# Head rows of keys and queries as contiguous DRAM rows, time mixing and experts in one block, four result copies on ScalarE

**Profile.** The page is one execution under the profiler, slowest core; times in us unless marked ns, Lnnn a source line. Parts: engine busy times, 40 slices in busy tenths (PEclk is TensorE's granted clock), DMA queues, the critical chain, the costliest instruction groups (busy, mean ns, idle before and its releaser), DMA issues. The chain is left out here.

```text
span 940.1 us, 18101 instructions
## 1 busy us (share of the span) xinstructions
PE 834.2 (89%) x6672; PEld 532.6 (57%) x6672; DVE 690.1 (73%) x1027; ACT 519.2 (55%) x951; POOL 362.4 (39%) x294
## 2 busy tenths in 40 slices
PE   4979799999999999989999999996688959999994
PEld 3843233333333333333587887985576647888883
DVE  5769699999999999991265665579985755444376
ACT  4320488778787877877642324436582414555442
POOL 5330244535644644577012000007856740343300
PEclk9975699999999999999999998997965979999998
DMA  5535211111111111000093000001042231333252
GB/s 198 202 119 218 96 42 49 48 53 51 49 58 58 55 52 52 18 15 20 21 284 4 1 1 12 1 1 55 5 192 80 82 73 36 112 106 109 86 173 68
DMA packets 58631, 69.44 MB, mean 74 GB/s; under 512 B 24016, under 2 KB 45648, under 8 KB 58160
## 3 DMA queue, kind: packets, MB, share of 16 engines
q1 hardware_dynamic: 54415, 57.75, 20.4%
q0 software_dynamic: 3408, 9.38, 2.8%
q10 hardware_dynamic: 721, 1.15, 0.4%
HBM read 39.53 MB, written 26.62 MB: 70 GB/s over the span
## 5 line engine op out<-in xcount | busy, mean ns | idle before, releaser
L668 ACT ACTIVATE probs_t<-psum 128x512 f32<-128x512 f32 x512 | 271.9, 601 | 119.6 <-PE psum L768 117.0
L682 DVE TENSOR_REDUCE row_max<-psum 128x1 f32<-128x1024 f32 x256 | 298.8, 1215 | 16.4 <-PE psum L752 16.2
L609 POOL TENSOR_TENSOR lut_sum<-lut_sum,lut_tmp 128x1072 f32<-128x1072 f32 x60 | 151.0, 2516 | 177.2 <-DVE lut_tmp L707 176.5
L752 PE MATMUL psum<-KS,QS 48*128 48x512 f32 x512 | 186.6, 472 | 24.8 <-DVE row_max L682 20.4
L768 PE MATMUL psum<-QS,KS 50*128 50x512 f32 x512 | 197.7, 462 | 1.0 <-ACT probs_t L668 0.9
L768 PEld LDWEIGHTS psum<-QS,KS 50*128 50x128 f32 x512 | 83.5, 187 | 137.7 <-ACT probs_t L668 133.9
L780 PE MATMUL psum<-probs_t,VS 128*32 128x512 f32 x1024 | 141.5, 611 | 8.2 <-ACT o_sb L550 8.2
L752 PEld LDWEIGHTS psum<-KS,QS 48*128 48x128 f32 x512 | 82.1, 200 | 79.2 <-DVE row_max L682 68.4
L2226 POOL DMA_INDIRECT y_rows<-y_slot,ids x39 | 37.5, 962 | 84.7 <-ACT y_slot L2283 84.7
L707 DVE TENSOR_SCALAR lut_tmp<-lut_idx,lut 128x1072 f32<-128x1072 int32 x60 | 48.2, 805 | 10.1 <-POOL lut_sum L609 10.1
L780 PEld LDWEIGHTS psum<-probs_t,VS 128*32 128x32 f32 x1024 | 23.9, 108 | 45.2 <-ACT probs_t L668 34.3
(11 more groups left out here) (299 smaller groups left out, 1834.2 us busy)
## 6 DMA issues: line engine op xcount, KB each, us to landing
KS<-k_rows SPq DMA_DIRECT2D x31, 192.0 KB
QS<-q_rows SPq DMA_DIRECT2D x31, 192.0 KB
x_rows<-zero_rows SPq DMA_DIRECT2D x1, 4992.0 KB, 18.1
x_slot<-x_rows SPq DMA_DIRECT2D x39, 128.0 KB, 2.1
m_raw<-experts_w SPq DMA_DIRECT2D x2, 2432.0 KB, 12.3
q_rows<-part SPq DMA_DIRECT2D x8, 512.0 KB, 4.8
y_token<-y_rows SPq DMA_DIRECT2D x8, 512.0 KB, 7.8
x_tok<-x SPq DMA_DIRECT2D x4, 512.0 KB, 7.5
```

What stands on the lines that cost most here:

```text
L609: nc.gpsimd.tensor_tensor(wsum[:, c % 2, :], wsum[:, c % 2, :], wtmp[:, slot % 2, :], ALU.add).then_inc(lut_add, 1)
L668: nc.scalar.activation(pt[:, k % NPT, :], ring(k)[:], ACT.Exp, scale=float(E) ** -0.5).then_inc(p_ready, 1)
L682: nc.vector.tensor_reduce(mx[:, n % 2, col:col + 1], m.psum[:, 2 * (k % 2):2 * (k % 2) + 2, :], AX_XY, ALU.max).then_inc(max_done, 1)
L752: mm = nc.tensor.matmul(MX[k % 2][h][:], QS[n % NQK][rows(g, NROW), st * P:(st + 1) * P], KS[n % NQK][rows(g, NROW), h * BLK:(h + 1) * BLK ...
```

**Timings so far.**

| what | value |
|---|---|
| median of three runs | 942.49 us (940.9 to 944.89) |
| time of the profiled execution, its span | 941.96 us, 940.1 us |
| PE busy | 834.2 us (89%) |
| VectorE (DVE) busy | 690.1 us (73%) |
| ScalarE (ACT) busy | 519.2 us (55%) |
| GpSimd (POOL) busy | 362.4 us (39%) |
| loads of K and of Q rows, each | 32 of 192 KB |
| attention, first score product to last | 58.7 to 457 us |
| result copies to `s_tok` on VectorE | 8 of about 0.68 us, 754.5 to 763.4 us |

**Reference program.**

```python
xn = layernorm(x)
q, k = rope(xn @ W_Q.T), rope(xn @ W_K.T); v = xn @ W_V.T
s = softmax(q k^T / 16) v @ W_O.T                 # layer 0: attention
x = x + s * silu(swiglu_ffn(xn))                  # layer 0: ffn, weights looked up in a table of 16
xn = layernorm(x)
s = y(r, w, k, v) @ Wout                          # layer 1: time mixing, state = (1 - w) * state + k v^T
g = silu(shared_expert(xn) + top2_of_8_experts(xn))
x = x + s * g
```

**Patch.** It touches two places. First, `q_rows` and `k_rows` get another order of dimensions in DRAM, so that the 48 rows a load reads follow one another at one stride; key features are interleaved in the weights to match, so keys get a cosine table of their own (one more input load, 512 KB). Second, the bodies of the time-mixing block become functions that the expert block calls first on each engine, so the two blocks are one; the first four of the eight copies of `wout` results move from VectorE to ScalarE, and the last two splits of expert weights on VectorE move behind the first splits of the expert stage's tokens.

```diff
-        m.q_rows = nc.dram_tensor("q_rows", (len(Q_SLOTS), 2, HEADS, HALF, T), F32, kind="Internal").ap()
-        m.k_rows = nc.dram_tensor("k_rows", (len(K_SLOTS), KV * HD, T), F32, kind="Internal").ap()
+        m.q_rows = nc.dram_tensor("q_rows", (HEADS * HALF, 2, len(Q_SLOTS), T), F32, kind="Internal").ap()
+        m.k_rows = nc.dram_tensor("k_rows", (KV * HD, len(K_SLOTS), T), F32, kind="Internal").ap()
...
-            queue.dma_start(m.KS[q][rows, :].bitcast(F32), m.k_rows[:, kv * HD:(kv + 1) * HD, seq]
-                         ).then_inc(m.qk_in[q], 16)
+            queue.dma_start(m.KS[q][rows, :].bitcast(F32),
+                            m.k_rows[kv * HD:(kv + 1) * HD, :, seq].rearrange("r s t -> (r s) t")).then_inc(m.qk_in[q], 16)
             queue.dma_start(m.QS[q][rows, :].bitcast(F32),
-                         m.q_rows[:, :, kv * G + g, :, seq].rearrange("s u d t -> (s u) d t")).then_inc(m.qk_in[q], 16)
+                            m.q_rows[(kv * G + g) * HALF:(kv * G + g + 1) * HALF, :, :, seq]
+                            .rearrange("d u s t -> (d u s) t")).then_inc(m.qk_in[q], 16)
...
-                    dst = m.q_rows[Q_AT[i], u, :, :, cols].rearrange("s h d t -> (h d) s t")
+                    dst = m.q_rows[:, u, Q_AT[i], cols]
                 else:
-                    dst = m.k_rows[K_AT[i], :, cols].rearrange("s r t -> r s t")
+                    dst = m.k_rows[:, K_AT[i], cols]
...
-        nc.vector.tensor_tensor(prod[:, 4, :], bank[6][:], cos[:, pos], ALU.mult).then_inc(prod_k, 1)
+        nc.vector.tensor_tensor(prod[:, 4, :], bank[6][:], cosk[:, pos], ALU.mult).then_inc(prod_k, 1)
...
+        sp.dma_start(cosk[:], a["cosk"]).then_inc(tab_in, 16)
...
-    with nc.Block() as block:
-        @block.sync
-        def _(sp):
+    def mix_sync(sp):
...
+        def keep_result(i):
+            act.wait_ge(so_ps, i + 1)
+            nc.scalar.activation(m.s[:, 2 * i:2 * i + 2, :], bank[4 + i].rearrange("p (n e) -> p n e", n=2),
+                                 ACT.Copy).then_inc(so_done_act, 1)
...
         high_w(4)
         high_w(5)
+        keep_result(0)
+        keep_result(1)
         take_y(act, NCH - 1)
+        keep_result(2)
+        keep_result(3)
         high_w(6)
         high_w(7)
...
             m.once_normed(dve, 0)
-            for n in range(0, NT, 2):
-                dve.wait_ge(so_ps, n // 2 + 1)
-                nc.vector.tensor_copy(m.s[:, n:n + 2, :], bank[4 + n // 2 % 4].rearrange("p (n e) -> p n e", n=2)
-                                      ).then_inc(so_done, 1)
-                if n % 4 == 2:
-                    low_w(4 + n // 4)
+        low_w(dve, 4)
+        for i in range(4, NT // 2):
+            dve.wait_ge(so_ps, i + 1)
+            nc.vector.tensor_copy(m.s[:, 2 * i:2 * i + 2, :], bank[i].rearrange("p (n e) -> p n e", n=2))
+            if i == 5:
+                low_w(dve, 5)
...
             for i in range(4, NT // 2):
-                pe.wait_ge(so_done, i - 3)
+            pe.wait_ge(so_done_act, i - 3)
                 out_product(i)
...
         @block.vector
         def _(dve):
+            m.mix_vector(dve)
...
             low_x(0)
+            m.low_w(dve, NE - 2)
+            m.low_w(dve, NE - 1)
```

More of the change, by code:

```diff
@@ L136, in qkv_stage @@
     cos = at("cos", [P, S], F32, b); b += S * 4
+    cosk = at("cosk", [P, S], F32, b); b += S * 4
     sin = at("sin", [P, S], F32, b); b += S * 4
@@ L240, in rope @@
         if tb == 0:
-            dve.wait_ge(tab_in, 48)
+            dve.wait_ge(tab_in, 64)
         if tb >= 1:
@@ L1757, in time_mix_stage @@
     names = ("mask_in", "a_zero", "lev_take", "ad_put", "kt_ps", "kt_done", "u_ps", "st_done", "ty_ps", "tyh_done", "tyl_done",
-             "so_ps", "so_done")
-    (mask_in, a_zero, m.lev_take, ad_put, kt_ps, kt_done, u_ps, st_done, ty_ps, tyh_done, tyl_done, so_ps, so_done) = (
+             "so_ps", "so_done_act")
+    (mask_in, a_zero, m.lev_take, ad_put, kt_ps, kt_done, u_ps, st_done, ty_ps, tyh_done, tyl_done, so_ps, so_done_act) = (
         sem(n) for n in names)
@@ new lines, in mix_sync @@
+    def mix_sync(sp):
+        sp.dma_start(masks[:], a["masks"]).then_inc(mask_in, 16)
+        sp.dma_start(diag[:], a["diag"]).then_inc(mask_in, 16)
+        sp.dma_start(m.raw[:, SHARED], a["experts_w"][:, SHARED]).then_inc(shared_in, 16)
+        sp.wait_ge(lev_ps, (SMALL + 1) * NCH)
+        sp.wait_ge(r_back, NH * NCH)
+        for i in range(2):
+            c = slice(i * NE * EW // 2, (i + 1) * NE * EW // 2)
+            sp.dma_start(m.raw[:, c], a["experts_w"][:, c]).then_inc(raw_in, 16)
+        sp.wait_ge(raw_in, 32)
@@ new lines, in mix_gpsimd @@
+    def mix_gpsimd(pool):
+        nc.gpsimd.memset(heads[:], 0.0).then_inc(heads_ready, 1)
+        pool.wait_ge(heads_ready, 1)
+        for h in range(NH):
+            nc.gpsimd.memset(heads[h * LD:(h + 1) * LD, h:h + 1], 1.0).then_inc(heads_ready, 1)
+            pool.wait_ge(heads_ready, 2 + h)
+        for g in range(KC, NCH):
+            m.zero_odd(pool, g)
+        for g in range(KC, NCH):
+            m.pair_decays(pool, 1, g)
+            m.scale_k(pool, 1, g)
+        for s in HALVES[1:]:
+            for g in range(NCH):
+                m.pair_decays(pool, s, g)
+            for g in range(NCH):
+                m.scale_k(pool, s, g)
+        for n in range(NT):
+            m.send_rows(pool, n)
@@ new lines, in take_y, with mix_scalar, high_w @@
+    def take_y(act, g):
+        act.wait_ge(ty_ps, g + 1)
+        bb, ct = divmod(g, KC)
+        nc.scalar.activation(yh[:, ct, bb * S:(bb + 1) * S], m.psum[:, 2 * (g % 2):2 * (g % 2) + 2, :]
+                             .rearrange("p b c -> p (b c)"), ACT.Copy).then_inc(tyh_done, 1)
+    def mix_scalar(act):
+        def keep_result(i):
+            act.wait_ge(so_ps, i + 1)
+            nc.scalar.activation(m.s[:, 2 * i:2 * i + 2, :], bank[4 + i].rearrange("p (n e) -> p n e", n=2),
+                                 ACT.Copy).then_inc(so_done_act, 1)
+        def high_w(i):
+            e = ORDER[i]
+            nc.scalar.activation(m.wh[:, expert(e)], m.raw[:, expert(e)], ACT.Copy).then_inc(m.w_hi, 1)
+        for g in range(NCH):
+            for h in range(NH):
+                other = slice((1 - h) * LD, (2 - h) * LD)
+                nc.scalar.activation(R2[g][other, h, :], m.ident1[other, 0:1].broadcast_to([LD, S]), ACT.Copy,
+                                     scale=0.0).then_inc(r2_zero, 1)
+        for g in range(NCH):
+            act.wait_ge(r_done, NCH + g + 1)
+            for h in range(NH):
+                rows = slice(h * LD, (h + 1) * LD)
+                nc.scalar.activation(R2[g][rows, h, :], group(m.R, g)[rows, :], ACT.Copy).then_inc(r2_in, 1)
+        m.show_totals(act, 4)
+        m.show_totals(act, 8)
+        for g in range(NCH):
+            act.wait_ge(lev_ps, 2 * ((g + 2) % NCH + 1))
+            nc.scalar.activation(A[g][:].rearrange("p n t -> p (n t)"), m.ident1[:, 0:1].broadcast_to([P, NS * CH]),
+                                 ACT.Copy, scale=0.0).then_inc(a_zero, 1)
+        m.show_totals(act, 16)
+        for g in range(NCH):
+            act.wait_ge(r_done, SMALL * NCH + g + 1)
+            for h in range(NH):
+                rows = slice(h * LD, (h + 1) * LD)
+                nc.scalar.activation(group(m.R, g)[rows, :], R2[g][rows, h, :], ACT.Copy).then_inc(r_back, 1)
+        for g in range(NCH):
+            act.wait_ge(a_zero, g + 1)
+            act.wait_ge(lev_take, SMALL * NCH + g + 1)
+            for q in range(4):
+                r = slice(QB * q, QB * (q + 1))
+                nc.scalar.activation(A[g][r, :, r], AD[g][r, :, :], ACT.Copy).then_inc(ad_put, 1)
+        for g in range(NCH):
+            act.wait_ge(kt_ps, g + 1)
+            if g >= 2:
+                act.wait_ge(u_ps, g - 1)
+            nc.scalar.activation(kT[g % 2][:], m.psum[:, 4:6, :].rearrange("p b (n c) -> p (b n) c", c=P),
+                                 ACT.Copy).then_inc(kt_done, 1)
+            if g == 1:
+                act.wait_ge(shared_in, 16)
+                act.wait_ge(ad_put, 4 * NCH)
+                act.wait_ge(k_done, (NL - 1) * NCH)
+                nc.scalar.activation(m.wh[:, SHARED], m.raw[:, SHARED], ACT.Copy).then_inc(m.e_wh, 1)
+            if g >= 2:
+                take_y(act, g - 2)
+            if g == 2:
+                act.wait_ge(raw_in, 32)
+                high_w(0)
+                high_w(1)
+        high_w(2)
+        high_w(3)
+        take_y(act, NCH - 2)
+        high_w(4)
+        high_w(5)
+        keep_result(0)
+        keep_result(1)
+        take_y(act, NCH - 1)
+        keep_result(2)
+        keep_result(3)
+        high_w(6)
+        high_w(7)
@@ new lines, in low_w, with low_y @@
+    def low_w(dve, i):
+        e = ORDER[i]
+        dve.wait_ge(m.w_hi, i + 1)
+        nc.vector.tensor_tensor(m.wl[:, expert(e)], m.raw[:, expert(e)], m.wh[:, expert(e)],
+                                ALU.subtract).then_inc(m.w_lo, 1)
```

(257 more changed lines are left out.)

259 lines of the change are left out of this document (removed).

**Outcome.** Change in run time: -2.6%.

| | before | after |
|---|---|---|
| median | 943.69 us (4 runs, 940.9 to 946.47) | 919.95 us (4 runs, 918.13 to 920.28) |
| profiled execution, its span | 941.96, 940.1 us | 920.28, 918.5 us |
| TensorE (PE) busy | 834.2 us | 833.5 us |
| VectorE busy | 690.1 us | 687.9 us |
| first, last row-maximum product starts | 58.7, 418.3 us | 54.2, 406.6 us |

The ratio of after to before is 0.9744, with a 95% interval of 0.9711 to 0.9778. The engines do the same work in the same busy time; what went is idle time, and it went in two places.

The account below looks back on a forecast made before the run. The prediction held that the change acts where TensorE stands still, so time removed there mostly reaches the end. Its terms, 3.5 + 6 + 9.5 = 19 us, gave 923.5 us, range 915 to 933.

Parts of the forecast that it names:

- K and Q loads use only a few of the 16 DMA engines: Start of attention: DMA busy 0.27 at 103 GB/s because of outer dimensions 3 and 6; 48 evenly spaced rows should use all.
- 3.5 us at the start: Start of attention: first K and Q pair lands before projections end, removing PE's 4.1 us wait for Q rows; counted 3.5 us.
- the deduction: Start of attention: first V copies still gate the second maximum, so 3.5 us were counted of the 4.1 us wait.
- VectorE's 8.0 us wait for the look-up indices vanishes: Attention: index loads end over 10 us earlier, so VectorE's 8.0 us wait goes; PE partly had other work, counted 6 us.
- Sixteen loads of K and Q rows at 270 GB/s: Start of attention: first four pairs, 3.1 MB, need 11.5 us at 270 GB/s, not about 30 us at 103.
- 9.5 us at the boundary: Between time mixing and experts: 7.4 us gap and 1.7 us copy wait go; shared expert starts about 762, not 772.1 us.
- the 1.7 counted: Between time mixing and experts: TensorE's 1.7 us wait for a VectorE copy goes, as the copy moves to free ScalarE.

**Why the prediction held, and where its terms were off.**

The forecast was 923.5 us, between 915 and 933, and 919.95 was measured. The places and the mechanisms were the right ones. The three terms, 3.5, 6 and 9.5 us, come out at 4.5, 7.2 and 10.4 us in the pair of profiles, each a little short, though the first two lie within what the runs of several kernels leave open; and one rate that the forecast counted on did not come. The spans of the two profiles differ by 21.6 us; the medians differ by 23.7, 2 us more, because the profile of before is of a faster execution than its median.

**K and Q loads use only a few of the 16 DMA engines, because their sources have outer dimensions of 3 and 6.** Right, and the main cause in attention. While they ran alone the engines were busy 0.27 of the time before and 0.98 after; the average of 3 and 6 engines would be 0.28 of 16. With the new layout kept and the same rows read as 3 x 16, the share was 0.19 and the kernel took 942.31 us, the time of before, with the merged block still in it: its attention was slower than before, by about what the boundary gained. The Trainium skill says on its page "DMA: Bandwidth & Descriptors", in the section "Why a DMA increments its semaphore by 16 and not by 1", that a copy gets the largest number of engines up to 16 that divides the slowest dimension of both its sides. By that, K and Q loads got 3 and 6 engines before, with 48 rows on the other side, 16 after, and 3 with the rows read as 3 x 16; the shares of 0.27, 0.98 and 0.19 agree.

**3.5 us at the start, of the 4.1 us that TensorE waited for the first Q rows, less something for the first V copies.** The wait went whole, and the V copies held TensorE for 0.22 us only, so the deduction was too large. The first score product starts 4.5 us earlier (54.2 against 58.7 us), and VectorE's maxima 5.0 us earlier (55.06 against 60.04); 0.3 us of it is that the projections ended earlier in this profile. In the five kernels that load all rows the new way that product starts at 54.0 to 55.2 us, so the gain is 3.5 to 4.7 us.

**VectorE's 8.0 us wait for the look-up indices vanishes, worth 6 us because TensorE has other work in part of it.** The wait vanished, and TensorE had indeed stood for only 5.3 us of it. The stretch from the first to the last row-maximum product fell from 359.6 to 352.4 us, 7.2 us. Where the index loads were held back until the 25th or 26th row maximum, the stretch grew by 5.8 us for waits of 6.5 and 7.7 us, and with slower K and Q loads by 17.1 us for a wait of 15.8. So three quarters or more of the wait count, and 6 us of 8 lie at the low end. VectorE is busy 97 of the 100 us from 150 to 250, so little of an early stop of VectorE can be caught up there. Less can reach the end of the kernel: in the profiled execution with the wait of 7.7 us the last row-maximum product started 6.7 us later than after, but the kernel ended only 1.9 us later, its time-mixing stage having taken 178.2 us instead of 183.5, at a higher granted clock; the medians of the two kernels with held loads are about 7 us above after, with executions from 920.5 to 929.3 us beside one of 951.35.

**Sixteen loads of K and Q rows at 270 GB/s, taken from the stores behind them, so that the index loads end over 10 us earlier.** The rate did not come: with all engines busy the loads moved 205 GB/s. That it did no harm is margin and not reckoning: the index loads still went out 17 us earlier (76.7 instead of 93.7 us), and 13 us would have been enough, as VectorE's first look-up moved from 102.27 to 89.09 us.

**9.5 us at the boundary, from the end of the block and from copies on a free ScalarE.** Measured 10.4 us: from the last copy of a time-mixing output to the end of the span 179.1 us against 189.5. Most of it is the block: with the blocks merged and all eight copies back on VectorE, TensorE's 1.7 us wait is in place and that stretch takes 181.4 us, 8.1 less than before; the copies are worth the other 2.3 us in the trace, near the 1.7 counted, but the kernel's time, 919.24 us, does not show them. TensorE no longer stands for 7.4 us between its last `wout` product and the first transposes, of which 4.2 us passed before GpSimd's last scatter ended and 3.2 with no engine computing; and the transposes and first expert products, which ran at a granted clock of 0.50 to 0.62 after that gap, now run at 1.00 (1.04 us for eight transposes instead of 1.94). The low clock was no part of the forecast's reasons.

So the main causes of the 23.7 us are two. With the new layout alone the kernel took 929.73 instead of 942.28 us: loads on all engines let attention start 4.7 us earlier and spare VectorE an 8.0 us wait for loads queued behind them. With one block alone, half of the result copies on ScalarE and two weight splits moved, it took 928.54 us; of these 13.7 us, 9.9 are the boundary in its profile, and 2.3 lie in the time-mixing stage ahead of it, which differed by up to 5 us between profiles of kernels that have the same code there, along with TensorE's granted clock. What sets that clock was not tested; with both parts together that stage took 183.5 us, before 183.0, so it gave nothing to the difference of the two profiles.

**What to carry to other kernels.**

Look at the DMA share while a wait for a load lasts. Here a share of 0.19 or 0.27 with a queue full of work came from transfers that used a few engines each, and reading the same bytes as evenly spaced rows was worth 12.6 us, part of it through what stood behind those loads in the queue. A wait of the engine that is busiest in the following stage is mostly paid: three quarters or more of VectorE's wait came back as a later end of attention. Where one stage's last products and the next one's first ones are on the same engine, letting both stand in one instruction list gave back the gap of 7.4 us and the clock that fell in it.

**What was not expected of the hardware.**

With all engines at work, K and Q loads cost more engine time per byte. From 46 to 52 us of after, 205 GB/s at a share of 0.98 are 205 / (0.98 x 16) = 13 GB/s for a busy engine; before, 103 / (0.27 x 16) = 24, and with three engines 76 / (0.19 x 16) = 25. The stores and other transfers that follow in after reach 311 / (0.86 x 16) = 23. So the loads, which write 48 partitions each, got twice the rate from almost four times the busy engines. Over the steady part of attention (150 to 250 us) the share rose from 0.18 to 0.27 at 52 and 55 GB/s, without cost there. Where these loads meet was not tested.

SyncE was also quicker at issuing them: a K load held its queue for 0.76 us before and 0.42 us after (medians).
